# Row index: ones at experts and a third of the ones at rows on VectorE, rows without a token spread over 128 tokens, sixteen buffer fills behind product 12

**Profiler page.** How to read it: one execution, slowest core, us unless ns; L and a number is a source line. 1 busy time by engine, 2 the same in 40 slices (tenths; PEclk the granted TensorE clock), 3 DMA queues, 4 the chain that set the end, 5 groups by cost and what they waited for, 6 DMA issues and landing times.

```text
span 493.7 us, 7389 instructions
## 1 busy us (share of the span) xinstructions
PE 367.6 (74%) x2133; PEld 295.0 (60%) x2133; DVE 303.3 (61%) x847; ACT 253.6 (51%) x609; POOL 278.9 (56%) x328
## 2 busy tenths in 40 slices
PE   8998207899999558015739799999946999888830
PEld 7983004344489557014528589878833899888730
DVE  2778035755567423134386589999976887777722
ACT  3332004288556414104418688787723898787720
POOL 7299971877877750777500010615371378788780
PEclk9998757999999957557669899999977999999995
DMA  4870500596276694336625313312017674666616
GB/s 105 215 195 5 212 0 2 139 308 216 62 214 161 117 59 129 112 97 211 227 115 228 92 44 100 102 48 84 20 57 196 184 155 106 155 135 158 138 34 222
DMA packets 59244, 63.69 MB, mean 129 GB/s; under 512 B 10885, under 2 KB 48326, under 8 KB 58310
## 3 DMA queue, kind: packets, MB, share of 16 engines
q1 hardware_dynamic: 45126, 40.97, 27.5%
q0 software_dynamic: 10912, 11.05, 14.6%
q10 hardware_dynamic: 3168, 11.22, 5.8%
HBM read 32.54 MB, written 23.68 MB: 114 GB/s over the span
## 4 chain that ended last, share of the span: by engine, by line
PE 50%; DVE 17%; POOL 15%; issue 9%; DMA 6%; ACT 2%; DVEq 0%; POOLq 0%; ACTq 0%
PE ps L1684 7%; PE ps L1822 6%; PE ps L2078 6%; PE ps L1685 6%; PE ps L1686 6%; PE ps L1811 5%; POOL in_row L805 4%; POOL ygat L836 4%; DVE hid_lo L1462 3%; POOL which L802 3%; PE ps L1886 2%; PE ps L2080 2%; PE ps L1898 2%; DMA xr_c<-hd,invx 2%; POOL xr_b L825 1%
## 5 line engine op out<-in xcount | busy, mean ns | idle before, releaser
L1018 ACT ACTIVATE hid<-ps,cols 128x512 f32<-128x512 f32 (+3 forms) x84 | 52.1, 621 | 32.0 <-PE ps L1686 29.4
L1462 DVE TENSOR_TENSOR hid_lo<-hid,hid_hi 128x512 fp32r<-128x512 f32 (+3 forms) x84 | 49.1, 602 | 25.6 <-ACT hid_hi L1022 24.7
L854 POOL DMA_INDIRECT disp<-stage,idx x32 | 33.8, 1058 | 44.2 <-DVE idx L1536 36.0
L836 POOL DMA_INDIRECT ygat<-yd,idxy x36 | 36.0, 1001 | 26.5 <-DMA yd<-yr 15.8
L1022 ACT ACTIVATE hid_hi<-ps,cols 128x512 fp32r<-128x512 f32 (+3 forms) x73 | 45.3, 620 | 0.0
L825 POOL DMA_INDIRECT xr_a<-hd,invx x24 | 28.3, 1181 | 21.4 <-DVE invx L1270 14.4
L895 POOL DMA_INDIRECT out_dram<-ysb,xrow_a x16 | 26.3, 1645 | 23.3 <-DVE ysb L1650 18.3
L1684 PE MATMUL ps<-in_hi,wc 128*128 128x512 f32 (+3 forms) x84 | 33.4, 397 | 7.0 <-DVE in_lo L1391 7.0
L935 ACT ACTIVATE hid<-ps,cols 128x512 f32<-128x512 f32 x35 | 23.9, 686 | 27.3 <-PE ps L1811 12.1
L1811 PE MATMUL ps<-h_f,raw 128*128 128x512 f32 x70 | 37.0, 614 | 0.0
L1822 PE MATMUL ps<-yg,raw 128*128 128x512 f32 x62 | 31.8, 599 | 2.4 <-DVE yg L1309 2.4
(11 more groups left out here) (322 smaller groups left out, 1152.0 us busy)
## 6 DMA issues: line engine op xcount, KB each, us to landing
disp<-empty ACTq DMA_DIRECT2D x16, 616.5 KB, 3.7
g0a<-gt_d SPq DMA_DIRECT2D x6, 1280.0 KB, 8.0
w1d<-wf SPq DMA_DIRECT2D x15, 512.0 KB
yd<-yr SPq DMA_DIRECT2D x33, 128.0 KB, 2.8
xrow_a<-disp SPq DMA_DIRECT2D x16, 137.0 KB, 3.3
rawf_a<-in_L_ffn_w_dram SPq DMA_DIRECT2D x8, 256.0 KB, 2.9
rawf_b<-in_L_ffn_w_dram SPq DMA_DIRECT2D x8, 256.0 KB
raw<-in_L_ffn_We_dram SPq DMA_DIRECT2D x2, 960.0 KB, 6.9
```

Source lines behind the costliest of these rows:

```text
L836: G.indirect_dma_start(out=ygat[:, i, k, :], out_offset=None, in_=yd, in_offset=bass.IndirectOffsetOnAxis(ap=idxy[:, i, k:k + 1].bitcast(U ...
L1018: A.activation(hid[:, n % 4, lo:hi], src, ACT.Gelu_apprx_tanh, bias=bias).then_inc(s_hid, 1)
L1462: V.tensor_tensor(hid_lo[:, n % RING, a:b], hid[:, n % 4, a:b], hid_hi[:, n % RING, a:b].bitcast(F32), ALU.subtract).then_inc(s_lo, 1)
```

**Timings so far.**

| what | value |
|---|---|
| three timed runs | 496.39, 497.5, 498.24 us; median 497.5 us |
| the profiled execution | 495.82 us |
| its span, first to last instruction | 493.7 us |
| mean granted TensorE clock | 0.871 of full speed |
| recurrence and routing | from 0 to about 48 us |
| wait of DVE for POOL's index | from 47.6 to 69.6 us |
| index on DVE, ACT and TensorE | from 69.6 to 84.1 us |
| dense part | until about 138 us |
| sparse part | until about 196 us |
| gathering back, with the first quarters of the conditioned layer | until about 255 us |
| rest of the conditioned layer | until about 378 us |
| second FFN | until 493.7 us |

**Reference program.**

```python
def reference(x, cond, ...):                 # x: (64, 32, 128); 64 sequences of 32 steps
    h = rnn(x, cond)                         # next_h = tanh(x_t @ Wx + b + prev_h @ Wh), 32 steps
    y = gelu(h @ ws1 + bs1) @ ws2 + bs2      # shared expert, every token
    aff = softmax(h @ Wr + br)               # router over E = 31 experts
    vals, idx = top_k(aff, 3)                # each token goes to 3 experts
    for e in range(31):
        y += gate_e * (gelu(h @ We1[e] + Be1[e]) @ We2[e] + Be2[e])
    x = x + (y + h)                          # residual of the layer and of the FFN
    c = cond_layer(x)                        # 4 experts + 1 shared, 128 -> 512 -> 128, gates per sequence
    x = x + moe_ffn(c)                       # 8 experts, top 2, 128 -> 512 -> 128, relu
```

**Modification.**

- `which0` is written by DVE, for all 36 choices of a partition in one operation (`experts()`), between `tables0(1)` and the last `gates_T_out`. POOL's `places(q)` ends with the last small operation and signals there.
- `in_row` is written by POOL for quarters 0 and 1 (signal `s_inr`) and by DVE for quarter 2, in one operation behind the three `parts_of`. TensorE's index product of quarter 2 waits for that.
- The residual additions of POOL come in another order: quarters 2 and 3 behind all the index work.
- The token part is one more than the token's number in its tile (`part_one`), so that 0 now marks a row without a token. Such a row gets the number of its own partition: 128 different tokens for the 128 rows of a half. That takes one more DVE operation on 66 elements, and one on POOL when the constants are made.
- The sixteen buffer fills of ACT stand behind blocks 12 to 27 of the conditioned layer (`FILL_AT = 12`).
- The loads `load(t)` share 16 semaphores instead of 23; loads 16 to 22 wait for loads 0 to 6.

```diff
@@ -70,6 +70,8 @@
 RW0 = 4
 WHOLE = 12582912.0
+
+FILL_AT = 12
 WC_AT = list(range(5, 30, 5))
@@ -313,8 +315,10 @@
         u_cnt = at("u_cnt", 188 * KB + 320, [P, E0], F32)
         invx = at("invx", 186 * KB + 320, [P, NH0], I32)
...
+        part_one = sb("part_one", [P, 1], F32)
         g3 = sb("g3", [P, T0, K0], F32)
         kk0 = sb("kk0", [P, M0], F32)
         run0 = sb("run0", [P, E0], F32)
@@ -388,7 +392,7 @@
         s_fill = sem("s_fill")
         s_base = [sem(f"s_base{p}") for p in range(2)]
         s_disp = sem("s_disp")
-        s_ld = [sem(f"s_ld{k}") for k in range(NTAU)]
+        s_ld = [sem(f"s_ld{k}") for k in range(XR)]
         s_w1d = [sem(f"s_w1d{k}") for k in range(2)]
         s_sa = [sem(f"s_sa{k}") for k in range(2)]
         s_gath = s_sa + [s_disp]
...
@@ -683,8 +688,10 @@
             def load(t):
+                if t >= XR:
+                    sp.wait_ge(s_ld[t - XR], 16)
                 rows_of = disp_rs[0:TS, t, :] if t < STATIC else disp[bass.ds(first_of[t - STATIC], TS, step=S1), :]
-                sp.dma_start(xrow(t), rows_of.rearrange("(a p) c -> p a c", p=P)).then_inc(s_ld[t], 16)
+                sp.dma_start(xrow(t), rows_of.rearrange("(a p) c -> p a c", p=P)).then_inc(s_ld[t % XR], 16)
             def weights(t):
@@ -772,12 +779,14 @@
             link(G.tensor_copy(half_no[:], no_i[:, 0:NH0]))
             link(G.iota(part_i[:], pattern=[[0, 1]], base=0, channel_multiplier=1))
             link(G.tensor_copy(part_no[:], part_i[:]))
+            link(G.tensor_scalar(part_one[:], part_no[:], 1.0, None, ALU.add))
...
+                pool.wait_ge(s_h, min(T, 8 * q + 9))
                 G.tensor_tensor(x_f[:, cut], x_f[:, cut], h_f[:, cut], ALU.add).then_inc(s_res, 1)
             def places(q):
@@ -796,21 +805,24 @@
                 link(G.tensor_scalar(of, of, -WHOLE, None, ALU.add))
                 link(G.tensor_scalar(past, of, -float(STEP0), None, ALU.mult))
                 link(G.tensor_tensor(past, past, tile, ALU.add))
-                link(G.tensor_tensor(first_v[:, cut, :], past, of, ALU.add))
-                for i in range(4 * q, 4 * q + 4):
-                    for k in range(K0):
-                        G.tensor_scalar(which0[:, i, k, :], cf[:, 0:E0], exp_v[:, i, k:k + 1], None, ALU.is_equal)
+                G.tensor_tensor(first_v[:, cut, :], past, of, ALU.add).then_inc(s_dec, 1)
+                pool.wait_ge(s_dec, q + 1)
+
+            def ones_at_rows(q):
                 for i in range(4 * q, 4 * q + 4):
                     for k in range(K0):
                         op = G.tensor_scalar(in_row[:, K0 * i + k, :], row_no[:], row_v[:, i, k:k + 1], None,
                                              ALU.is_equal)
-                op.then_inc(s_dec, 1)
-
-            for q in range(SQ):
-                pool.wait_ge(s_h, 8 * q + 9)
-                residual(q)
-                places(q)
-            pool.wait_ge(s_h, T)
+                op.then_inc(s_inr, 1)
+
+            residual(0)
+            places(0)
+            ones_at_rows(0)
+            residual(1)
+            places(1)
+            places(2)
+            ones_at_rows(1)
+            residual(2)
             residual(SQ)
@@ -1023,11 +1035,11 @@
                                      bias=bias).then_inc(s_hia, 1)
                     if n in (3, 7, 11):
                         x1_hi((n + 1) // 4)
-                    if 1 <= n <= N_PIECE:
-
-                        if n == 1:
+                    if FILL_AT <= n < FILL_AT + N_PIECE:
+
+                        if n == FILL_AT:
                             act.wait_ge(s_away, 1)
-                        act.dma_start(disp_k[n - 1], empty9[:].rearrange("p s c -> p (s c)")).then_inc(s_fill, 16)
+                        act.dma_start(disp_k[n - FILL_AT], empty9[:].rearrange("p s c -> p (s c)")).then_inc(s_fill, 16)
                     if n in (22, 25, 28, 31):
                         k = (n - 22) // 3
                         act.wait_ge(s_xtp, k + 1)
@@ -1203,7 +1215,7 @@
                 cut = slice(4 * q, 4 * q + 4)
                 dve.wait_ge(s_rk, q + 1)
-                dve.wait_ge(s_pk, 21)
+                dve.wait_ge(s_pk, 22)
                 ranks = ps[:, 7, 128:128 + 5 * E0].rearrange("p (i e) -> p i e", e=E0)
                 link(V.tensor_tensor(slot0[:, cut, :], ranks[:, 0:4, :],
                                      run0[:].unsqueeze(1).broadcast_to([P, 4, E0]), ALU.add))
@@ -1234,12 +1246,17 @@
                     V.tensor_copy(tab0[:], u_e[0:1, :]).then_inc(s_tab, 1)
                     V.tensor_scalar(u_one[:], u_e[0:N0, :], part_no[0:N0, 0:1], None, ALU.is_equal).then_inc(s_tab, 1)
+            def experts():
+
+                dve.wait_ge(s_dec, SQ)
+                link(V.tensor_tensor(which0[:], cf[:, 0:E0].unsqueeze(1).unsqueeze(1).broadcast_to([P, T0, K0, E0]),
+                                     exp_v[:].unsqueeze(3).broadcast_to([P, T0, K0, E0]), ALU.is_equal))
+
             def halves():
                 link(V.tensor_tensor(y_later[:], u_end[:], u_m[:], ALU.subtract))
                 link(V.tensor_tensor(y_later[:], y_later[:], y_const[:], ALU.add))
-                dve.wait_ge(s_dec, SQ)
                 link(V.tensor_tensor(which[:], which0[:],
                                      y_later[:].unsqueeze(1).unsqueeze(1).broadcast_to([P, T0, K0, E0]), ALU.mult))
                 link(V.tensor_reduce(later_v[:], which[:], AX, ALU.add))
@@ -1255,8 +1272,14 @@
                                 half_v[:, 4 * q:4 * q + 4, :].unsqueeze(3).broadcast_to([P, 4, K0, NH0]),
                                 ALU.is_equal).then_inc(s_oh, 1)
                 dve.wait_ge(s_oh, 2 * q + 1)
-                V.tensor_scalar(in_half[:, cut, 0, :], at_half[:, cut, :], part_no[:, 0:1], None, ALU.mult
+                V.tensor_scalar(in_half[:, cut, 0, :], at_half[:, cut, :], part_one[:, 0:1], None, ALU.mult
                                 ).then_inc(s_oh, 1)
+
+            def ones_at_rows(q):
+                V.tensor_tensor(in_row[:, 4 * K0 * q:4 * K0 * (q + 1), :].rearrange("p (i k) r -> p i k r", k=K0),
+                                row_no[:].unsqueeze(1).unsqueeze(1).broadcast_to([P, 4, K0, TR]),
+                                row_v[:, 4 * q:4 * q + 4, :].unsqueeze(3).broadcast_to([P, 4, K0, TR]),
+                                ALU.is_equal).then_inc(s_oh, 1)
             def results0():
@@ -1266,7 +1289,8 @@
             def tokens_of_rows():
                 dve.wait_ge(s_invp, 1)
-                link(V.tensor_copy(in_tile[:], ps[:, 7, 0:NH0]))
+                link(V.tensor_scalar(no_token[:], ps[:, 7, 0:NH0], 0.0, part_one[:, 0:1], ALU.is_equal, ALU.mult))
+                link(V.scalar_tensor_tensor(in_tile[:], no_token[:], -1.0, ps[:, 7, 0:NH0], ALU.add, ALU.add))
                 V.scalar_tensor_tensor(invx[:], ps[:, 7, NH0:2 * NH0], float(P), in_tile[:], ALU.mult,
                                        ALU.add).then_inc(s_inv, 1)
@@ -1297,6 +1321,7 @@
                     dve.wait_ge(s_cols, 1)
             tables0(0)
             tables0(1)
+            experts()
             gates_T_out(3)
@@ -1343,6 +1368,7 @@
             halves()
             for q in range(SQ):
                 parts_of(q)
+            ones_at_rows(SQ - 1)
             tokens_of_rows()
             for n in range(J0, N_ITEMS0):
                 hg0(n)
@@ -1832,8 +1858,11 @@
             def tokens_of_rows(q):
-                pe.wait_ge(s_dec, q + 1)
-                pe.wait_ge(s_oh, 2 * q + 2)
+                if q < SQ - 1:
+                    pe.wait_ge(s_inr, q + 1)
+                    pe.wait_ge(s_oh, 2 * q + 2)
+                else:
+                    pe.wait_ge(s_oh, 2 * SQ + 1)
                 pe.wait_ge(s_ohb, q + 1)
                 if q == 0:
                     pe.wait_ge(s_run, SQ)
@@ -2037,7 +2066,7 @@
             def turn(t):
-                pe.wait_ge(s_ld[t], 16)
+                pe.wait_ge(s_ld[t % XR], 16 * (t // XR + 1))
                 if t >= 2:
                     pe.wait_ge(s_xlo, NT0 + t - 1)
                 for a in range(2):
```

More of the change, by code:

```diff
@@ L315, in build @@
         in_tile = at("in_tile", 186 * KB + 1120, [P, NH0], F32)
+        no_token = at("no_token", 189 * KB, [P, NH0], F32)
         part_i = sb("part_i", [P, 1], I32)
         part_no = sb("part_no", [P, 1], F32)
+        part_one = sb("part_one", [P, 1], F32)
         g3 = sb("g3", [P, T0, K0], F32)
@@ L411, in build @@
         s_dec = sem("s_dec")
+        s_inr = sem("s_inr")
         s_ohb = sem("s_ohb")
```

**After the run.** Change in run time: -5.8%.

The changed kernel took 468.53 us as the median of 4 runs (466.84 to 469.54), the kernel before 496.94 us as the median of 4 runs on the same chip (495.91 to 498.24). The ratio is 0.9424, with a 95% interval of 0.9387 to 0.946: 5.8% faster. The profiled execution took 466.84 us, its span 464.9 us, at a mean granted TensorE clock of 0.898. The forecast was 472.5, with a range of 464 to 482.

The account below looks back on a forecast made before the run. All three engines wait for POOL's index list, then come 66 gathers, the last landing and the sparse part's end. 495.8 - 20.6 + 0.3 - 1.0 - 5.0 - 0.6 + 2.0 = 470.9, as a median 472.5; range 464 to 482.

Parts of the forecast that it names:

- Index, -20.6: Index ahead of the gathers: VectorE's 21.9 us wait for POOL goes, first `at_half` at 53.1 instead of 73.72.
- The rule on the shared port pair: Index: two-input VectorE instructions and POOL instructions reading SBUF exclude each other, giving -20.0 instead of -20.6.
- Extra operation, +0.3: Index path on VectorE: one more operation on 66 elements, with its link, costs 0.3 us.
- TensorE's clock, -1.0: Index products: with a shorter idle piece the clock's fall may not come; worth 0 to 1.7 us, taken as -1.0.
- The gathers' pace: POOL's 66 gathers: the same 96.2 us as before, from 64.8 to 161.0.
- the fast rhythm: Rival on POOL's gathers: 0.99 us each, up to 11 us less, giving 462 to 467; chance 0.08.
- different rows that hold up the issue: Rival on POOL's gathers: different rows read slower than one, 25 us lost at 1.84 us each; chance 0.02.
- Last landing, -5.0: End of the gathers: with 128 different rows the last takes 2.8 us instead of 7.81; bounds 0 and -5.2.
- Its tail stays as it is: TensorE behind the last gather: it keeps up with two gathers a tile, so its tail is unchanged.
- that rival (0.15): End of the gathers: the single row was not the cause of the slow end, giving 477.5; chance 0.15.
- Fills, -0.6 and +2: Buffer fills: -0.6 from leaving the gathers back; +2 from delaying stores ACT waits for in the conditioned layer, bounds 0 and +7.

Follow-up runs that it names:

- E4: Changed kernel with `in_row` of quarter 2 written by POOL, behind quarter 1 and ahead of the residuals, instead of VectorE: 465.98 us, ratio 0.9377 to the kernel before.
- E8: Changed kernel with twelve extra, unread TensorE matmuls of 128 columns ahead of the index products: 470.25 us, executions 461.41 to 473.89, too wide for a ratio.
- E11: Changed kernel with all `in_row` on POOL and twelve extra TensorE products ahead of the index products: 466.91 us, ratio 0.938 to the kernel before.
- E10: E4's kernel run again, all `in_row` on POOL, on another chip: 467.34 us, ratio 0.9374 to the kernel before.
- E2: Kernel before with only the 128 rows: a row without a token reads its own partition's token instead of token 0; 490.29 us, ratio 0.9844.
- E5: Changed kernel with all rows without a token reading token 0 again, same number of operations: 475.43 us, ratio 0.9534 to the kernel before.
- E6: Changed kernel with rows without a token reading 8 different tokens for each half instead of 128: 468.11 us, ratio 0.9379 to the kernel before.
- E1: Kernel before with only the sixteen buffer fills moved behind blocks 12 to 27: 497.07 us, ratio 0.998.
- E7: Changed kernel with the buffer fills back behind blocks 1 to 16 (`FILL_AT = 1`): 472.87 us, ratio 0.9484 to the kernel before.
- E9: The changed kernel run again unedited, on another chip, as reference for two variants: 471.01 us, ratio 0.9428 to the kernel before.
- E3: Changed kernel with `which0` written by POOL again, in 36 small operations behind each quarter's places: 475.25 us, ratio 0.9557 to the kernel before.

**Why the prediction was right.**

- **Index, -20.6: right, its last part by luck.** -20.46 by the trace. The wait is gone as forecast; `in_row` of quarter 1 stood behind the signal, so that its 8.79 us instead of 6.98 cost nothing. The way from the multiplication to `at_half` was 4.12 us where I took 4.15, but from other parts: the multiplication took 1.45, not 2.30, and the small operation on `later_v` (L1263) took 1.02 instead of 0.20, beside POOL's residuals. That the two cancel is luck. E4, with the residuals elsewhere, is 0.5 earlier at that point. The rule on the shared port pair ("SBUF — State Buffer", the Trainium skill) would have given -20.0, so the sum of row durations came closer; but on what happens the trace agrees with the rule: L1263 ends at 53.00, with POOL's second residual (52.95), as if it had waited for it.
- **Extra operation, +0.3: right.** From the first `at_half` to the first gather it took 11.71 instead of 11.40; first gather -20.15.
- **TensorE's clock, -1.0: did not come.** From `at_half` to `no_token` it took 9.93, before 9.94, and the windows of the changed kernel show the clock fall as before, with TensorE busy again from 55.67:

```profile
54.00:56.00 2.00, 0.33 (x5) 0.36 (x6) 1.93 (x5) 1.72 (x6) 0.00 (x0) 0.97 0.94 317
56.00:58.00 2.00, 2.00 (x12) 1.49 (x10) 1.96 (x4) 1.02 (x4) 0.00 (x0) 0.50 1.04 440
58.00:60.00 2.00, 2.00 (x7) 0.71 (x7) 1.08 (x1) 1.09 (x3) 0.00 (x0) 0.68 0.44 184
```

  The idle piece is 2.72 us instead of 23.21, and that was not enough. Without one (E8 against the change, E11 against E10) the term is 1.6 and 1.1. Its bounds, 0 to -1.7, held it at their end.
- **The gathers' pace: right.** First to last issue is 94.90 us, before 95.16, so neither the fast rhythm (0.08) nor different rows that hold up the issue (0.02) came.
- **Last landing, -5.0: right, with its cause.** -5.34 by the trace, just outside the bound of -5.2. E2 gives it alone, E5 takes it away, and E6 shows that the single row was the cause, so that rival (0.15) falls. "Its tail stays as it is" held only as a sum: TensorE's tail was 1.7 shorter at the higher clock, and the last store 1.6 longer behind it. In the changed kernel one row costs 8 us by E5's trace and 5.5 by the ratios.
- **Fills, -0.6 and +2: the cost was the term that was mis-sized.** From the first `combine` to the second it took 1.45 less. 0.63 of it is the wait of the earlier trace rows; the other 0.8 is TensorE's, whose clock rises 1.7 us earlier there, so that its 24 products between the two took 7.5 us instead of 8.3, and that is not shown to be the fills'. From the first `combine` to `exf`, E1 gave 0.85 and E7 0.98. The cost was 0: ACT's four `xtok` copies are 27.07, 27.13, 27.17 and 27.15 earlier, as much as what stands around them. SP's stores from `xtok` did land later, 3.8 us after their issue in the median and 6.8 at most, before 2.4 and 3.7; but the third copy comes 9.5 us after the first stores are issued (253.60), so there was room. The rows of before show the same room already, 290.29 less 280.67, and the prediction did not set it against the stores' landing. ACT's timeline, the third and fourth:

```profile
263.12 0.60 ACT L1048 ACTIVATE xtok<-ps 128x512 f32<-128x512 f32 x1
267.68 0.60 ACT L1048 ACTIVATE xtok<-ps 128x512 f32<-128x512 f32 x1
```

  The fills are now issued from 230.1 to 260.2. Two windows of their second half show why I feared otherwise, a DMA share of 0.84 and 0.87; but TensorE is busy 8.77 of 10 us, no less than in the same stretch before (8.65 in 275 to 285), and in full from 258:

```profile
248.00:258.00 10.00, 8.77 (x37) 7.20 (x38) 5.36 (x12) 5.14 (x9) 0.00 (x0) 0.83 0.84 293
258.00:268.00 10.00, 10.00 (x51) 8.35 (x50) 8.21 (x15) 8.46 (x16) 1.81 (x1) 1.00 0.87 309
```

- **The sum.** 495.8 with the measured terms (-20.15 with the extra operation, -0.26 in the gathers, -5.34 to the last tile, -1.4 to `exf`) is 468.6; the profiled execution is 1.8 below that, 1.7 of it in the second FFN. The median moved by 28.4 where 25.0 was forecast: of these 3.4, 2.0 is the fills' cost that wasn't there, 0.8 the larger gain up to `exf`, 0.3 the landing, 0.1 index and gathers, less 1.0 for the clock: 2.2. The other 1.2 is not explained by a stage; it is within what the second FFN alone differs by between executions (113.5 to 116.0 us in the traces of this case). So two errors of the sum, the fills' +2 and the clock's -1, partly cancelled.

**What to carry to other kernels.**

Find the one signal that a waiting engine needs, and look at what stands ahead of it in the other engine's program that the signal does not cover: 20 us came from what stands ahead of the signal, and from one operation in place of 36. Rows that are read only to fill a gather should not all name the same address; eight different ones were enough here. An idle piece that an edit shortens may still be followed by a lower clock: price such a term from 0. And where a stage is as long as forecast, look at its parts: in two places here unlike differences cancelled.

**What the runs showed of the hardware that I had not expected.**

- While gathers ran whose 128 reads all go to one row of 128 floats in DRAM, the DMA engines were busy 0.93 of the time at 66 GB/s (E5, 150 to 162); with 8 different rows (E6) 0.33 at 96 GB/s. Why one row is slow is not shown.
- TensorE's clock ahead of the index products: after idle pieces of 2.72 us (the change), 2.67 (E6), 2.57 (E5), 2.54 (E7) and 2.05 (E10) it fell, to 0.50 to 0.53 in the lowest window of 2 us; after one of 1.74 us (E4) and without one (E8, E11) it stayed at 1.00, and so it did after 0.63 us in E9, where it had risen at about 55. These are single executions, and E4 and E10 are the same kernel.
- A VectorE operation on 36 elements took 1.02 instead of 0.20 beside a POOL addition of 512 elements a partition, and POOL's `in_row` rose from a mean of 0.58 to 0.73 us (change) and 1.00 (E3) beside VectorE's work. In these rows the loss fell on either engine, and on short operations too.
